# Layer 0's attention: scores computed a second time with keys on the partitions, less the maxima, and sums from a column of ones

### What is the reference?

```python
x = x + tanh(g_xattn[0]) * L0_xattn(layernorm(x), ctx, ctx, Wq, bq, Wk, bk, Wv, bv, Wo, bo)
# inside, for each batch and head, hd = 8:
scores = einsum('bhqd,bhkd->bhqk', rope(q), rope(k)) / sqrt(hd)
attn = softmax(scores)                 # over the 256 keys
out = einsum('bhqk,bhkd->bhqd', attn, v)
out = out.reshape(B, S, 128) @ Wo + bo
```

### What was edited?

Work goes in pairs of tiles (32 pairs; a tile is two heads, 128 queries and 256 keys, one PSUM bank), and four pairs make a group of one query tile. Scores with queries on the partitions are still made, six pairs ahead, but only for the maxima. When a group has all 16 maxima, GpSimd cuts them into three bf16 parts, TensorE turns them and VectorE copies them to SBUF. Each pair's scores are then made again with keys on the partitions, and a product of a 0/1 matrix with the rows of maxima is added in PSUM, so that ScalarE takes the exponentials of 128 x 512 directly, without a sum, into the layout that the values need. The values have a ninth column of ones that gives the sums. At the end of a group the outputs are gathered, turned to reach the sums, inverted, spread by GpSimd, turned back and multiplied in, and then projected and stored. The transposes of probabilities, their scaling, and their copies are gone.

```diff
+            pool.wait_ge(heads_marked, 2)
+            nc.gpsimd.memset(v9[:, :, :, HD:HD + 1], 1.0)
+            nc.gpsimd.memset(max_rows[:, :, :], 0.0)
+            marks = [max_rest[:, g, :].unsqueeze(2).broadcast_to([P, 8, P]) for g in range(2)]
+            nc.gpsimd.tensor_tensor(head_of, marks[0], marks[1], ALU.add).then_inc(made, 1)
...
-        A0 = attention(HD, False, UNITS * B)
...
+        GROUPS, PAIRS = 2 * B, 8 * B
+        AHEAD = 6
...
+        def in_half(g, m):
+            return 2 * (m ^ g)
+
+        def rows_of(g, n=64):
+            return slice(64 * g, 64 * g + n)
...
+        def less_max_bank(t):
+            return ps[:, 3 + (9 * (t // 8) + 1 + t % 8) % 3, :].rearrange("p (s c q) -> p s c q", s=2, c=2)
+
+        def a0_score(pe, p):
+            G, m = p // 4, p % 4
+            b = G // 2
+            if p % 8 == 0:
                 pe.wait_ge(part[f"landed{b % 2}"], 16 * 4 * (b // 2 + 1))
-
-        def value0(u, c, j):
-            h = 4 * (u % 4) + j
-            return v_all[:, 2 * A0.batch(u) + c, h * HD:(h + 1) * HD]
-
-        A0.score, A0.ready, A0.value, A0.before_weigh = score0, ready0, value0, clear_outputs
-        A0.wo = lambda i: w0[:, 5 + i, :]
-        A0.output, A0.bias = lambda g: att[:, tile(g)], col(C_BO0)
+            if p:
+                pe.wait_ge(a0["maxed"], 2 * p - 1)
+            for s in range(2):
+                for g in range(2):
+                    r = rows_of(g)
+                    mm = nc.tensor.matmul(ps[:, (2 * p + g) % 3, S * s:S * s + S], qk6[r, 0, in_half(g, m) + s, tile(G)],
+                                          qk6[r, 1, in_half(g, m) + s, S * b:S * b + S], start=True, stop=True)
+                    if s == 1:
+                        mm.then_inc(a0["scored"], 1)
+
+        def a0_less_max(pe, p):
+            G, m = p // 4, p % 4
+            b = G // 2
+            if m == 0:
+                pe.wait_ge(a0["copied"], G + 1)
+                if G:
+                    pe.wait_ge(a0["exped"], 8 * G)
+            else:
+                pe.wait_ge(a0["exped"], 8 * G + 2 * m - 1)
+            out = [less_max_bank(2 * p + g) for g in range(2)]
+            for s in range(2):
+                for c in range(2):
+                    for g in range(2):
+                        r, h, k0 = rows_of(g), in_half(g, m) + s, S * b + P * c
+                        nc.tensor.matmul(out[g][:, s, c, :], qk6[r, 1, h, k0:k0 + P], qk6[r, 0, h, tile(G)],
+                                         start=(s == 0 and c == 0), stop=False, skip_group_check=True)
+            for s in range(2):
+                for g in range(2):
+                    r = rows_of(g)
+                    mm = nc.tensor.matmul(out[g][:, s, :, :], head_of[r, in_half(g, m) + s, :],
+                                          max_rows[r, G % 2, :].unsqueeze(1).broadcast_to([64, 2, P]), start=False, stop=True,
+                                          skip_group_check=True)
+                    if s == 1:
+                        mm.then_inc(a0["less_max"], 1)
+
+        def a0_weigh(pe, p):
+            G, m = p // 4, p % 4
+            b = G // 2
+            pe.wait_ge(a0["exped"], 2 * p + 2)
+            if m == 0 and G >= 2:
+                pe.wait_ge(a0["stored"], G - 1)
+            for c in range(2):
+                for g, s in ((0, 0), (0, 1), (1, 0), (1, 1)):
+                    h = 8 * g + in_half(g, m) + s
+                    j = h % 4
+                    mm = nc.tensor.matmul(ps[32 * j:32 * j + HD + 1, 6 + G % 2, tile(h // 4)], v9[:, 2 * b + c, h, :],
+                                          prob_tile(2 * p + g)[:, s, c, :], start=(c == 0), stop=(c == 1), skip_group_check=True)
+            mm.then_inc(a0["weighed"], 1)
+
+        def a0_turn_maxima(pe, G):
+            pe.wait_ge(a0["parted"], G + 1)
+            if G:
+                pe.wait_ge(a0["exped"], 8 * (G - 1) + 6)
+            for g in range(2):
+                mm = nc.tensor.matmul(ps[rows_of(g, 24), 3, 0:P], max_parts[:, G % 2, g, :, :].rearrange("p h k -> p (h k)"), identb[:, :],
+                                      start=True, stop=True, skip_group_check=True)
+            mm.then_inc(a0["turned"], 1)
+
+        def a0_turn_sums(pe, G):
+            pe.wait_ge(a0["gathered"], G + 1)
+            for m in range(4):
+                mm = nc.tensor.transpose(ps[:, 6 + G % 2, tile(m)], onorm[:, tile(m)], ident[:, :])
+            mm.then_inc(a0["summed"], 1)
+
+        def a0_widen(pe, G):
+            pe.wait_ge(a0["spread"], G + 1)
+            for m in range(4):
+                mm = nc.tensor.transpose(ps[:, 6 + G % 2, tile(m)], inverse_wide[:, tile(m)], ident[:, :])
+            mm.then_inc(a0["widened"], 1)
+
+        def a0_project(pe, G):
+            pe.wait_ge(a0["normed"], G + 1)
+            for m in range(4):
+                mm = nc.tensor.matmul(ps[:, 6 + G % 2, 0:P], w0[:, 5 + m, :], onorm[:, tile(m)], start=(m == 0), stop=(m == 3))
+            mm.then_inc(a0["outed"], 1)
+
+        def a0_pe(pe):
+            clear_outputs(pe)
+            pe.wait_ge(made, 3)
+            for n in range(-AHEAD, PAIRS + 5):
+                if n + AHEAD < PAIRS:
+                    a0_score(pe, n + AHEAD)
+                if 0 <= n < PAIRS:
+                    a0_less_max(pe, n)
+                if 2 <= n < PAIRS + 2:
+                    a0_weigh(pe, n - 2)
+                if n % 4 == 3 and -1 <= n < PAIRS - 1:
+                    a0_turn_maxima(pe, (n + 1) // 4)
+                if n >= 6 and n % 4 == 2:
+                    a0_turn_sums(pe, (n - 6) // 4)
+                if n >= 7 and n % 4 == 3:
+                    a0_widen(pe, (n - 7) // 4)
+                if n >= 8 and n % 4 == 0:
+                    a0_project(pe, (n - 8) // 4)
+
+        def a0_dve(v):
+            def maxima(p):
+                G, m = p // 4, p % 4
+                if m == 0 and G >= 2:
+                    v.wait_ge(a0["parted"], G - 1)
+                for g in range(2):
+                    v.wait_ge(a0["scored"], 2 * p + g + 1)
+                    nc.vector.tensor_reduce(max0[:, G % 2, g, in_half(g, m):in_half(g, m) + 2],
+                                            ps[:, (2 * p + g) % 3, :].rearrange("p (s k) -> p s k", s=2), X, ALU.max,
+                                            negate=True).then_inc(a0["maxed"], 1)
+
+            for n in range(-AHEAD, PAIRS + 4):
+                if n + AHEAD < PAIRS:
+                    maxima(n + AHEAD)
+                if n % 4 == 3 and -1 <= n < PAIRS - 1:
+                    G = (n + 1) // 4
+                    v.wait_ge(a0["turned"], G + 1)
+                    v.wait_ge(made, 3)
+                    for g in range(2):
+                        ins = nc.vector.tensor_copy(max_rows[rows_of(g, 24), G % 2, :], ps[rows_of(g, 24), 3, 0:P])
+                    ins.then_inc(a0["copied"], 1)
+                if n >= 6 and n % 4 == 2:
+                    G = (n - 6) // 4
+                    v.wait_ge(a0["summed"], G + 1)
+                    nc.vector.reciprocal(inverse0.rearrange("p (m j) -> p m j", m=4),
+                                         ps[:, 6 + G % 2, HD:HALF:32].rearrange("p (m j) -> p m j", m=4)).then_inc(a0["inverted"], 1)
+                if n >= 7 and n % 4 == 3:
+                    G = (n - 7) // 4
+                    v.wait_ge(a0["widened"], G + 1)
+                    nc.vector.tensor_tensor(onorm[:, :], onorm[:, :], ps[:, 6 + G % 2, :], ALU.mult).then_inc(a0["normed"], 1)
+
+        def a0_act(act):
+            for n in range(PAIRS + 5):
+                if n < PAIRS:
+                    for t in (2 * n, 2 * n + 1):
+                        act.wait_ge(a0["less_max"], t + 1)
+                        if n >= 4:
+                            act.wait_ge(a0["weighed"], n - 3)
+                        nc.scalar.activation(prob_tile(t), less_max_bank(t), ACT.Exp).then_inc(a0["exped"], 1)
+                if n >= 5 and n % 4 == 1:
+                    G = (n - 5) // 4
+                    act.wait_ge(a0["weighed"], 4 * G + 4)
+                    if G:
+                        act.wait_ge(a0["outed"], G)
+                    nc.scalar.copy(onorm[:, :], ps[:, 6 + G % 2, :]).then_inc(a0["gathered"], 1)
+                if n >= 8 and n % 4 == 0:
+                    G = (n - 8) // 4
+                    act.wait_ge(a0["outed"], G + 1)
+                    nc.scalar.activation(att[:, tile(G)], ps[:, 6 + G % 2, 0:P], ACT.Identity, bias=col(C_BO0)).then_inc(a0["stored"], 1)
+
+        def a0_pool(pool):
+            def spread(G):
+                pool.wait_ge(a0["inverted"], G + 1)
+                if G:
+                    pool.wait_ge(a0["widened"], G)
+                nc.gpsimd.tensor_copy(inverse_wide.rearrange("p (j r) -> p j r", r=32),
+                                      inverse0.unsqueeze(2).broadcast_to([P, 16, 32])).then_inc(a0["spread"], 1)
+
+            for G in range(GROUPS):
+                cut, rest = max_parts[:, G % 2, :, :, :], max_rest
```

(84 more changed lines are left out.)

### What did one profiled run look like?

The page is one execution under the profiler, slowest core; times in us unless marked ns, Lnnn a source line. Parts: engine busy times, 40 slices in busy tenths (PEclk is TensorE's granted clock), DMA queues, the critical chain, the costliest instruction groups (busy, mean ns, idle before and its releaser), DMA issues.

```text
span 856.2 us, 15326 instructions; the slowest of 8 cores (827.5 to 856.2 us)
## 1 busy us (share of the span) xinstructions
PE 730.2 (85%) x5978; PEld 465.3 (54%) x5978; DVE 511.6 (60%) x1100; ACT 371.6 (43%) x1228; POOL 137.5 (16%) x142
## 2 busy tenths in 40 slices
PE   6487777999999999999999999979859489956757
PEld 4255555533546556555666665659733365544536
DVE  2699996544524767766499999551454225501554
ACT  2388886311314555543376666322224123401251
POOL 1333332000002212212033322100060001200010
PEclk9789999899988888888999999969965555875798
DMA  6798000400200000000000000050130410220000
GB/s 165 177 201 287 2 2 25 173 0 1 83 1 0 1 2 1 2 1 1 2 1 1 2 1 2 1 196 2 52 119 1 100 39 1 67 85 4 0 1 4
DMA packets 27463, 38.57 MB, mean 45 GB/s; under 512 B 5632, under 2 KB 24832, under 8 KB 26496
## 3 DMA queue, kind: packets, MB, share of 16 engines
q1 hardware_dynamic: 27392, 37.60, 15.3%
HBM read 32.28 MB, written 5.31 MB: 44 GB/s over the span
## 4 chain that ended last, share of the span: by engine, by line
PE 72%; DVE 16%; issue 4%; ACT 4%; DMA 3%; SPq 0%; DVEq 0%; ACTq 0%
PE ps L444 9%; PE ps L1105 8%; PE ps L465 7%; DVE negmax L504 4%; PE ps L911 4%; PE ps L923 4%; PE ps L912 4%; PE ps L1080 3%; PE ps L1041 3%; DVE prob L514 3%; PE ps L1626 3%; DVE probT L497 2%; PE ps L320 2%; PE ps L1658 2%; PE ps L1109 2%
## 5 line engine op out<-in xcount | busy, mean ns | idle before, releaser
L504 DVE TENSOR_REDUCE negmax<-ps 128x4 f32<-128x1024 f32 (+1 forms) x108 | 122.2, 1133 | 54.7 <-PE ps L1627 24.1
L548 ACT ACTIVATE prob<-ps,negmax 128x256 f32<-128x256 f32 (+1 forms) x300 | 133.7, 463 | 44.1 <-DVE negmax L504 34.4
L534 POOL TENSOR_SCALAR prob<-prob,rsum 128x256 f32<-128x256 f32 (+1 forms) x75 | 77.0, 1026 | 363.1 <-DVE rsum L508 363.1
L497 DVE COPY probT<-ps 128x512 f32<-128x512 f32 x148 | 96.9, 681 | 31.4 <-PE ps L444 30.2
L514 DVE TENSOR_SCALAR prob<-prob,rsum 128x256 f32<-128x256 f32 (+1 forms) x225 | 91.6, 462 | 2.7
L444 PE MATMUL ps<-consts,prob 128*128 128x128 f32 x556 | 83.7, 296 | 0.0
L444 PEld LDWEIGHTS ps<-consts,prob 128*128 128x128 f32 x556 | 64.7, 149 | 25.5 <-issue 20.3
L465 PE MATMUL ps<-probT,v_all 128*64 128x256 f32 x448 | 66.9, 415 | 3.7 <-issue 3.2
L548 ACT ACTIVATE km<-ps,negmax 128x256 f32<-128x256 f32 (+1 forms) x132 | 58.8, 462 | 12.6 <-DVE negmax L504 7.1
L548 ACT ACTIVATION_READ_ACCUMULATOR prob<-ps,negmax 128x1 f32 x300 | 63.1, 210 | 0.0
L950 DVE TENSOR_TENSOR prob<-prob,ps 128x512 f32<-128x512 f32 (+1 forms) x36 | 22.6, 628 | 57.2 <-ACT prob L940 57.2
(11 more groups left out here) (309 smaller groups left out, 1178.0 us busy)
## 6 DMA issues: line engine op xcount, KB each, us to landing
arena<-in_e SPq DMA_DIRECT2D x2, 4096.0 KB, 14.7
arena<-qkscratch SPq DMA_DIRECT2D x16, 256.0 KB, 5.7
qkscratch<-arena SPq DMA_DIRECT2D x16, 192.0 KB, 5.1
mA<-in_m SPq DMA_DIRECT2D x1, 3072.0 KB, 13.5
w<-in_w SPq DMA_DIRECT2D x1, 2240.0 KB, 18.2
w<-in_relv SPq DMA_DIRECT2D x1, 2048.0 KB, 9.9
mA<-in_m SPq DMA_DIRECT2D x1, 1920.0 KB, 12.6
qkscratch<-arena SPq DMA_DIRECT2D x8, 128.0 KB, 4.6
```

What stands on the lines that cost most here:

```text
L497: copy(A.probT(u, c), ps[:, 4 + c, :]).then_inc(A.moved[c].sem, 1)
L504: nc.vector.tensor_reduce(negmax[:, u % 2, :], s, X, ALU.max, negate=True).then_inc(A.maxed.sem, 1)
L534: last = nc.gpsimd.tensor_scalar(rows, rows, rsum[:, u % 4, j:j + 1], None, ALU.mult)
L548: last = nc.scalar.activation(prob3[u % 3][:, j, 0:n], s, ACT.Exp, bias=negmax[:, u % 2, j:j + 1], accum_out=sums[:, u % 4, j:j + 1])
```

### What were the times without the change?

| | before |
|---|---|
| time, median of 3 runs (lowest to highest) | 835.89 us (835.59 to 836.69) |
| span of the profiled execution, slowest core | 856.2 us |
| span of core 4 in the same execution, granted clock | 828.5 us, 0.878 |
| median span of die 0 (cores 0 to 3), of die 1 (cores 4 to 7) | 843.6 us, 829.4 us |
| layer 0's attention on core 4, first score to last projection | 36.2 to 145.6 us |
| busy in it, from 60 to 130 us (70 us), core 4 | PE 54.43, DVE 69.21, ACT 58.71, POOL 24.50 us |
| granted clock, 60 to 130 us, core 4 | 1.00 |

### Faster or slower?

The edit saved 3.6% of the run time.

| | before | changed |
|---|---|---|
| time, median (lowest to highest) | 836.18 us (835.59 to 836.69), 4 runs | 806.38 us (805.03 to 818.71), 4 runs |
| ratio of the comparable runs | | 0.9639, 95% interval 0.9624 to 0.9653 |
| core 4: first score, start of the attention's last residual | 36.2, 146.0 us | 33.2, 112.4 us |
| core 4: duration of that stage | 109.8 us | 79.2 us |
| core 4: one unit or pair, steady | 3.13 us | 1.92 us |

The account below looks back on a forecast made before the run. VectorE was taken to bound the attention before, TensorE after, at 2.5 us a pair: 19 us saved, 8 lost at the start, some 3 for row overlap, written as 13 us. Forecast 823 us, range 808 to 836.

Parts of the forecast that it names:

- VectorE bounds the attention before, at 3.1 us a unit: Layer 0's attention before the change: VectorE is the limit, 23 units passing in 70 us, some 3.1 us each.
- The change takes VectorE to 1.65 us a pair and ScalarE to 1.4: Changed attention: VectorE keeps maxima (about 1.35 us) and 0.3 of group work; ScalarE two exponentials and copies, about 1.4.
- TensorE becomes the limit: Changed attention: TensorE, losing 1.09 us of transposes but gaining products, sets the pace at 2.5 us a pair.
- TensorE's cost of a pair: Changed attention: terms sum to 2.7 us, taken as 2.5 for the last six pairs and some overlap; 19 us saved.
- 0.5 us for the scores: TensorE, per pair: the scores made for the maxima, claimed to cost 0.5 us.
- 1.05 for the second scores: TensorE, per pair: eight 128-column and four 256-column bf16 matmuls, 0.09 us a piece if row halves overlap, 1.05 us.
- 0.62 for the values: TensorE, per pair: the values' sixteen products, claimed to cost 0.62 us.
- 0.58 for the group: TensorE, per group: two more sets of transposes (1.1), the 1.06 projection and small turns, 0.58 us a pair.
- 19 + 3: Pairs of the changed attention: 19 us saved by the lower cost of a pair, some 3 us more for row overlap.
- The start costs 8 us: Start of the attention: first exponential waits for six pairs of maxima, split, turn and copy; near 46.8 us, 8 late.
- The tail keeps its length near 10 us: End of the attention: length stays near 10 us, with more steps and no last copies.
- The way to the other side: TensorE's pairs: row halves do not overlap and weight loads show, 3.0 us a pair plus late start, 840 us; slower 0.12.

### Why the prediction had the direction right and the size wrong

The main cause of the measured 30 us: TensorE needs 1.92 us for a pair of tiles where the unit before took 3.13 us on VectorE. Over 32 pairs that rate gives 38.7 us, and 36.6 were gained between the first and the last exponential; the tail gave 2.1 more, and 8.1 us went back at the start of the stage, which makes 30.6 on core 4. TensorE's cost is that low because products of 64 rows on the two halves of the array overlap. This was shown by putting all of them on one half: a pair then took 2.55 us at full clock, 0.63 more, about 20 us over the 32 pairs. That kernel as a whole took 850.8 us instead of 806.4, since TensorE's clock, too, stayed at its lower level for longer.

- **VectorE bounds the attention before, at 3.1 us a unit.** Right: 69.21 us busy of 70. But it stood close ahead of others. With its scalings all but removed the kernel before saved only 8.4 us: ScalarE then was the busiest (60.97 us of 70), and a unit took 2.83 us. The 30 us needed relief on every engine.
- **The change takes VectorE to 1.65 us a pair and ScalarE to 1.4.** Right. VectorE: two maxima in 1.29 and (0.57 + 0.26 + 0.69) / 4 = 0.38 of group work, 1.67 by durations, and about 1.54 when its queue is full and its operations overlap; ScalarE: 1.09 + (0.59 + 0.37) / 4 = 1.33.
- **TensorE becomes the limit.** Right, and shown: with the eight fp32 transposes a pair put back as extra work the kernel took 837.5 us, 31.1 us more, all of the gain. VectorE is not far behind: with three scalings put back on it, about 0.8 us a pair, it became the limit (35.61 us busy of 36), at a price of 5.6 us.
- **The step that failed is TensorE's cost of a pair, put at 2.5 us where 1.92 was measured.** Its terms were 0.5 us for the scores, 1.05 for the second scores, 0.62 for the values and 0.58 for the group; they measured 0.23, 0.54, 0.55 and 0.6. The scores and the second scores were sized from a row of the kernel before in which four products of 256 columns took 0.61 us. That kernel kept all four on the same half of the rows, and the row is a duration: from start to start such a set costs 0.44. Overlap was meant to be in the 1.05 (0.09 us a product instead of 0.15, the same for 128 columns as for 256) and was worth 3 us more in the sum; but 1.05 is about what the second scores cost without any overlap, 0.45 + 0.53 = 0.98. So what the prediction took for a pair, 2.5, is what a pair costs without overlap, 2.55, and the overlap is worth 32 x 0.63, about 20 us, at full clock. The miss in the pairs is 32 x 0.58 = 19 us. Between the first and the last exponential 36.6 us were gained, where 19 + 3 were forecast. (The last sum, 19 - 8 + 3, is 14 and was written as 13.)
- **The start costs 8 us.** Right: the first exponential came 10.5 us after the first scores instead of 2.4, on every core.
- **The tail keeps its length near 10 us.** Nearly: from the end of the last exponential to the last residual it was 10.1 us before and is 8.0 now.
- **The way to the other side was that the halves do not overlap, 840 us.** That was the right question with the wrong size: without overlap a pair costs 2.55 us at full clock and not 3.0, and 806.4 + 20 makes about 826 us (an estimate), still faster than before. The kernel with all products on one half did end at 850.8 us, slower than before, but about half of its loss came with the clock, of which the prediction said nothing. The trace before held a hint, for column groups and not for row halves: its values run in four column groups, sixteen fp32 records in 0.62 us, 0.039 each, where fp32 transposes of the same 128 columns, without groups, took 1.09 / 8 = 0.136.

The Trainium skill, in TensorE: Matmul & The Clock Gate, Part 3 under "The mechanism", says that products in different row groups run at the same time and start about 4 ns apart. The overlap agrees with the traces here: 1,024 columns of bf16 went through in 0.23 us on two halves and in 0.44 us on one. The same section says that products keep their program order. Here it made no difference to the time whether those of the two halves alternated or came in runs of two and four (805.6 us against 806.4), and the records started in pairs either way, mostly 3 or 4 ns apart in the first order and 6 to 19 ns in the second. How runs of four overlap if their order is kept stays open.

### What carries over to other kernels?

Size a product by the distance between starts in a full queue, not by the duration of a short burst, and look which rows and columns of the array its neighbours use: two halves that are both in play cost half. Before work is moved off the busiest engine, see how far behind the next one stands; here it was 0.31 us of a 3.13 us unit, so that a change of one engine's work was worth 8 us and a change of all three 30. Helping VectorE with GpSimd has a price on VectorE itself, to be read from its own operations beside and away from GpSimd's.

### What was not expected of the hardware?

**The clock and one-sided products.** With all half-height products on rows 0 to 63 TensorE was busy for the full 20 us of each window from 60 to 100 us on core 5, yet its granted clock was 0.50 (1.2 GHz), and 1.00 (2.4 GHz) only from 100 us on; on core 3 it rose between 60 and 80 us. In the changed kernel, with both halves in use, core 4's clock was 0.50 up to 50 us and 1.00 from 54 us on. No run here says which property of the work made the difference. By the groups' times on core 0 (15.7 and 18.8 us at the lower level, 10.2 at the higher) it made up most of the 24 us that the lost overlap leaves of that kernel's 44. The stage took 27 us longer than in the changed kernel on core 3, where the clock rose first, and 37 to 39 us longer on the seven others.

**VectorE beside GpSimd.** Three fp32 scalings of 128x256 took VectorE 0.86 us with a GpSimd scaling beside only the last of them, as without any, and 1.27 us with one beside nearly all of it, while GpSimd's own stayed at 0.92 to 1.07. The Trainium skill, in SBUF — State Buffer, "Summary: rules for kernel authors", says of VectorE in a two-port mode and GpSimd that the second to issue is fully blocked until the first is done. Which mode VectorE's scalings ran in no row shows. The records here overlap and show a slowing by half, not a full stop; for this case the measurement decides.

**Stalls within a set of products.** On seven of the eight cores TensorE stands still once or twice in the stage for 1.0 to 2.8 us, between two products of the same set, where it waits for no other engine. On all seven one of these stalls lies between the transposes that turn the sums, at 78.5 to 82.8 us. The changed kernel's timeline on core 0, with an earlier one among the values:

```profile
73.14 0.39 PE L770 MATMUL ps<-prob,q_st 128*9 128x128 f32 x3
...
76.02 0.51 PE L770 MATMUL ps<-prob,q_st 128*9 128x128 f32 x11 [2.49 <-issue]
```

It is why the cores, and the groups of 7.7 us, spread: on core 0 one took 10.4 us, and on core 1 one 10.1. (The longest, 11.0 us on core 3, also holds a stretch at the lower clock.) With the extra scalings on VectorE all groups of cores 0 and 1 in that stretch took 9.3 us, which slack on TensorE would explain. The bulk loads of weights keep the DMA engines near full before that time (share 0.91 and 0.92 from 40 to 80 us on core 6) and less so from 80 us on (0.25 up to 100 us). That the engine waits for its instructions behind them is a guess; it was not tried, and what causes the stalls stays open.
